# Layer 0 experts of a graph network in a stage of their own, routed two out of four

**Profiler page.** How to read it: one execution, slowest core, us unless ns; L and a number is a source line. 1 busy time by engine, 2 the same in 40 slices (tenths; PEclk the granted TensorE clock), 3 DMA queues, 4 the chain that set the end, 5 groups by cost and what they waited for, 6 DMA issues and landing times. The chain is left out here.

```text
span 5104.6 us, 78287 instructions
## 1 busy us (share of the span) xinstructions
PE 3719.3 (73%) x23846; PEld 3304.4 (65%) x23846; DVE 3073.4 (60%) x6078; ACT 1884.4 (37%) x3206; POOL 3048.6 (60%) x2945
## 2 busy tenths in 40 slices
PE   3656656564799999999999999155565655644994
PEld 3444444443799999999999999144444444424993
DVE  6777777776577777777777777862222222275234
ACT  2000000002577777777777777120000000013552
POOL 1777777772666666666666666027777777702456
PEclk8888888885799999999999999678888888877997
DMA  3222222222222112221222222523333333301776
GB/s 112 55 56 55 55 55 55 55 55 78 52 42 46 41 42 44 42 44 40 44 44 42 40 46 40 207 88 103 104 105 103 103 103 103 100 26 62 213 224 186
DMA packets 225492, 397.13 MB, mean 78 GB/s; under 512 B 65042, under 2 KB 122620, under 8 KB 221500
## 3 DMA queue, kind: packets, MB, share of 16 engines
q0 software_dynamic: 109696, 205.97, 18.0%
q1 hardware_dynamic: 111916, 180.87, 10.8%
q10 hardware_dynamic: 3600, 6.56, 0.4%
HBM read 321.17 MB, written 72.00 MB: 77 GB/s over the span
## 5 line engine op out<-in xcount | busy, mean ns | idle before, releaser
L1435 POOL DMA_INDIRECT rgraph_rows<-t_src,rgraph_stage x1024 | 1190.1, 1162 | 689.3 <-DVE rgraph_val L1509 381.8
L518 POOL DMA_INDIRECT gin_rows<-t_row,gin_stage x832 | 786.5, 945 | 487.5 <-issue 264.6
L1522 DVE TENSOR_TENSOR rgraph_wide<-rgraph_hoth,rgraph_part 128x680 fp32r<-128x680 f32 x1024 | 831.4, 863 | 375.9 <-PE rgraph_sums L1653 351.6
L1653 PE MATMUL rgraph_sums<-rgraph_wide,rgraph_hot 128*128 128x340 f32 x6144 | 1023.3, 322 | 17.0 <-DVE rgraph_wide L1522 13.4
L1653 PEld LDWEIGHTS rgraph_sums<-rgraph_wide,rgraph_hot 128*128 128x128 f32 x6144 | 957.8, 189 | 29.9 <-issue 20.6
L518 POOL DMA_INDIRECT att_rows<-t_msg,att_stage x832 | 785.4, 944 | 269.0 <-issue 266.3
L658 PE MATMUL att_psW<-att_val,att_hot 128*128 128x260 f32 x1664 | 543.9, 498 | 444.8 <-DVE att_val L584 273.5
L658 PE MATMUL gin_psW<-gin_rows,gin_hot 128*128 128x256 f32 x1664 | 540.4, 496 | 437.7 <-DMA gin_rows<-t_row,gin_stage 263.2
L658 PEld LDWEIGHTS att_psW<-att_val,att_hot 128*128 128x128 f32 x1664 | 414.2, 255 | 574.3 <-issue 485.3
L658 PEld LDWEIGHTS gin_psW<-gin_rows,gin_hot 128*128 128x128 f32 x1664 | 417.4, 257 | 560.7 <-issue 477.7
L1564 ACT ACTIVATE rgraph_hot<-rgraph_iota,rout_lo 128x384 fp32r<-128x384 f32 x1024 | 546.2, 604 | 295.0 <-PE rgraph_sums L1653 281.9
(11 more groups left out here) (327 smaller groups left out, 5017.0 us busy)
## 6 DMA issues: line engine op xcount, KB each, us to landing
rgraph_lob<-t_lo SPq DMA_DIRECT2D x128, 256.0 KB, 3.3
ex_held<-e_w SPq DMA_DIRECT2D x118, 256.0 KB, 3.6
t_y<-rgraph_y SPq DMA_DIRECT2D x100, 256.0 KB, 2.4
addex_y<-t_y SPq DMA_DIRECT2D x25, 1024.0 KB, 5.0
rgraph_rows<-t_src,rgraph_stage POOLq DMA_INDIRECT x1024
t_ys<-ex_y SPq DMA_DIRECT2D x59, 256.0 KB, 4.2
att_rows<-t_msg,att_stage POOLq DMA_INDIRECT x832, 2.5
gin_rows<-t_row,gin_stage POOLq DMA_INDIRECT x832, 2.8
```

Of the source, the lines that this page charges most:

```text
L518: pool.indirect_dma_start(out=rows[s][:, t, :], out_offset=None, in_=table, in_offset=bass.IndirectOffsetOnAxis(ap=stage[s][:, t:t + 1], a ...
L1435: pool.indirect_dma_start(out=rows[s][:, t, :], out_offset=None, in_=table_src, in_offset=bass.IndirectOffsetOnAxis(ap=stage[s][:, t:t + 1 ...
L1522: done = nc.vector.tensor_tensor(wide[c % 2][:, p, :, :, :], hoth[:, tiles, :].unsqueeze(3).to_broadcast([P, TC, H3, SC]), part[:, p, tile ...
L1653: done = nc.tensor.matmul(sums[:, b, 0:H3 * SC], hot[:, t, b * P:(b + 1) * P], wide[c % 2][:, p, t - c * TC, :, :].rearrange("p n c -> p ( ...
```

**Starting point.**

- time, median of 3 (lowest to highest): 5105.34 us (5103.24 to 5106.86)
- the profiled execution, time and span: 5106.68 us and 5104.6 us
- busy over the span: PE, DVE, ACT, POOL: 73%, 60%, 37%, 60%
- 1700 to 2300 us, busy of 600 us: PE, DVE, ACT, POOL: 598.0, 450.6, 457.0, 381.0 us, granted clock 1.00
- 3600 to 4200 us (gathers of layer 1), busy of 600 us: PE, POOL: 361.4, 447.6 us, granted clock 0.83
- one mark of `hotT` (L1458, DVE), two a group: 476 ns
- rank reduction of the gates (L316), layer 0 and layer 1: starts at 3234.4 and 4651.2 us

**Reference program.**

```python
h = (x_flat @ W_gat).reshape(M, HEADS, NUM_EXPERTS)
e = leaky_relu(a_src[src] + a_dst[dst], negative_slope=0.2)      # 131072 edges and loops
...                                                              # softmax over the edges of a node
scores = layernorm(agg).reshape(M, HEADS, NUM_EXPERTS).mean(1)   # 4 scores a node
topk_s, topk_i = top_k(scores, 2)
w = softmax(topk_s)
for ei in range(4):
    g = where(topk_i == ei, w, 0.0).sum(-1)
    hh = gelu(x @ W1[ei] + b1[ei])                               # 256 -> 512
    out = out + g[..., None] * (hh @ W2[ei] + b2[ei])            # 512 -> 256
```

**Patch.**

`routing_with_experts` becomes `routing_graph`, without expert work and with two buffers for `hot`. `normalize_project` stores the normalized rows in DRAM. Behind the gates of layer 0 stand the dispatch that layer 1 uses and a new function, `routed_experts`: 55 units of 256 rows, each of one expert. A unit's rows are gathered, turned, multiplied by that expert's matrices (first product in fp32, second in three fp32r passes), stored, and gathered back by node. `add_experts` goes.

```diff
@@ normalize_project
                 wait(act, h_turned, n - 3)
+                if t_h is not None:
+                    if isinstance(n, int):
+                        wait(act, h_stored[k % 4], n // 4 * 16)
+                    else:
+                        act.wait_ge(h_stored[k % 4], (n - k) * 4 + k // 4 * 16)
...
+                if t_h is not None:
+                    sp.wait_ge(h_ready, n + 1)
+                    sp.dma_start(t_h[at(n, P), :], h[k % 4][:, :]).then_inc(h_stored[k % 4], 16)
+                if k % 2 == 1:
+                    rows(n, k)
...
@@ routing_with_experts -> routing_graph
-def routing_with_experts(nc, prefix, table_src, t_lo, tab, src_in, places, bound, gr, AGG, t_hT, t_y,
-                         w1, b1, w2, b2):
+def routing_graph(nc, prefix, table_src, t_lo, tab, src_in, places, bound, gr, AGG):
...
-        hot = m.sb("hot", [P, T, L3], F32R)
+        hot = [m.sb(f"hot{s}", [P, T, L3], F32R) for s in range(2)]
...
+            for s in range(2):
+                body(s, s)
+            with eng.Fori(1, G2 // 2 - 1) as i:
+                for s in range(2):
+                    body(i * 2 + s, s)
+            for s in range(2):
+                body(G2 - 2 + s, s)
...
-            def mark(n, half):
+            def mark(n, s):
+                wait(act, summed, (n - 1) * NC)
+                for t in range(T):
+                    nc.scalar.activation(hot[s][:, t, :], iota[:, :], ACT.Abs,
                                          bias=places.lo[:, at(n * T + t)], scale=-1.0).then_inc(apart_ready, 1)
...
+                for half in range(2):
+                    act.wait_ge(apart_ready, n * T + (half * 4 + 4))
+                    of = hot[s][:, half * 4:half * 4 + 4, :]
+                    nc.scalar.activation(of, of, ACT.Relu, bias=1.0, scale=-1.0).then_inc(hot_ready, 1)
...
-                wait(act, summed, n * NC)
-                mark(n, 1)
-                if j == 0 and not none(i):
-                    act.wait_ge(raw_in, i * 16 + 16)
-                    wait(act, hid_made, i * (EX0 * M0))
-                    nc.scalar.activation(hT[0][:, :, :], raw[:, :, :], ACT.Copy).then_inc(raw_high, 1)
-                if j == 0 and not first(i):
-                    gelu(i - 1, 3)
-                if j in (1, 2, 3) and not none(i):
-                    gelu(i, j - 1)
                 if not last(n):
-                    act.wait_ge(summed, n * NC + 2)
-                    mark(n + 1, 0)
+                    mark(n + 1, 1 - s)
...
-            def hidden(i, e):
...
-                if j == 0:
-                    if not none(i):
-                        hidden(i, 0)
-                    if not first(i):
-                        rows_of(i - 1, 3)
-                elif not none(i):
-                    if j == 1:
-                        hidden(i, 1)
-                    elif j == 2:
-                        rows_of(i, 0)
-                        hidden(i, 2)
-                    elif j == 3:
-                        rows_of(i, 1)
-                    elif j == 4:
-                        hidden(i, 3)
-                        rows_of(i, 2)
 
...
-def add_experts(nc, prefix, X, GT, t_y):
...
@@ new function
+def routed_experts(nc, prefix, X, t_row, t_ys, slot, gsel, ids, eid, ident, w1_in, w2, b1, b2):
+    with ExitStack() as stack:
+        m = Mem(nc, stack, prefix)
+        UH = HB + EX0 - 1
+        UNITS = 2 * UH - 1
+        R = 8
+        Y = 4
+        HELD = 3
+        rows = [m.sb(f"rows{r}", [P, 2, D]) for r in range(R)]
+        hT = [m.sb(f"hT{s}", [P, KD, W]) for s in range(2)]
+        full = m.sb("full", [P, M0, W])
+        hid = [[m.sb(f"hid{s}{k}", [P, M0, W], F32R) for k in range(2)] for s in range(2)]
+        held = [m.sb(f"held{k}", [P, KD, F0]) for k in range(HELD)]
+        y = [m.sb(f"y{s}", [P, 2, D]) for s in range(2)]
+        back = [m.sb(f"back{k}", [P, 2, D]) for k in range(Y)]
+        psT = [m.ps(f"psT{s}", [P, KD, W]) for s in range(2)]
+        psH = [m.ps(f"psH{j}", [P, 512]) for j in range(M0)]
+        psY = [m.ps(f"psY{s}", [P, 2, D]) for s in range(2)]
...
+        block = stack.enter_context(nc.Block())
+        BLOCKS = VB + 1
+        FIRST = UH + R
+        def steps(stages):
+            for u in range(UNITS + 1):
+                for lag, stage in stages:
+                    if 0 <= u - lag < UNITS:
+                        stage(u - lag)
+        def chosen(eng, u):
+            return at(eng.value_load(eid[0:1, u:u + 1], min_val=0, max_val=EX0 - 1))
+        @block.gpsimd
+        def _(pool):
+            def take(u):
+                wait(pool, turned, u - R + 1)
+                for q in range(2):
+                    pool.indirect_dma_start(
+                        out=rows[u % R][:, q, :], out_offset=None, in_=t_row,
+                        in_offset=bass.IndirectOffsetOnAxis(ap=ids[:, 2 * u + q:2 * u + q + 1], axis=0),
+                    ).then_inc(landed[u % R], 16)
+            def take_back(b):
+                if b == 0:
+                    for s in range(2):
+                        pool.wait_ge(y_stored[s], 16 * ((UH + 1 - s) // 2))
+                if b == HB:
+                    for s in range(2):
+                        pool.wait_ge(y_stored[s], 16 * ((UNITS + 1 - s) // 2))
+                wait(pool, added, 2 * (b - Y + 1))
+                for c in range(2):
+                    pool.indirect_dma_start(
+                        out=back[b % Y][:, c, :], out_offset=None, in_=t_ys[b // HB],
+                        in_offset=bass.IndirectOffsetOnAxis(ap=slot[:, b, c:c + 1], axis=0),
+                    ).then_inc(back_in[b % Y], 16)
+            for u in range(UNITS):
+                if u >= FIRST:
+                    take_back(u - FIRST)
+                take(u)
+            for b in range(UNITS - FIRST, BLOCKS):
+                take_back(b)
+        @block.tensor
+        def _(pe):
+            def turn(u):
+                pe.wait_ge(landed[u % R], 32 * (u // R + 1))
+                wait(pe, hT_ready, u - 1)
+                for q in range(2):
+                    for k in range(KD):
+                        last = nc.tensor.transpose(psT[u % 2][:, k, q * P:(q + 1) * P],
+                                                   rows[u % R][:, q, k * P:(k + 1) * P], ident[:, :])
+                last.then_inc(turned, 1)
+            def hidden(u):
+                pe.wait_ge(held_in[u % HELD], 16 * (u // HELD + 1))
+                pe.wait_ge(hT_ready, u + 1)
+                wait(pe, full_ready, u * M0)
+                for j in range(M0):
+                    for k in range(KD):
+                        last = nc.tensor.matmul(psH[j][:, 0:W], held[u % HELD][:, k, j * P:(j + 1) * P],
+                                                hT[u % 2][:, k, :], start=k == 0, stop=k == KD - 1)
+                    last.then_inc(made, 1)
+            def rows_of(u):
+                e = chosen(pe, u)
+                pe.wait_ge(hid_ready, u + 1)
+                wait(pe, y_ready, u - 1)
+                for q in range(2):
+                    for k in range(M0):
+                        for a, b in PASSES:
+                            of = w2[a][:, e, k, :].rearrange("p a c -> p (a c)")
+                            last = nc.tensor.matmul(psY[u % 2][:, q, :], hid[u % 2][b][:, k, q * P:(q + 1) * P], of,
+                                                    start=k == 0 and (a, b) == PASSES[0],
+                                                    stop=k == M0 - 1 and (a, b) == PASSES[-1])
+                last.then_inc(y_made, 1)
+            turn(0)
+            steps(((-1, turn), (0, hidden), (1, rows_of)))
+        @block.scalar
+        def _(act):
+            def turn(u):
+                act.wait_ge(turned, u + 1)
+                wait(act, made, (u - 1) * M0)
+                nc.scalar.activation(hT[u % 2][:, :, :], psT[u % 2][:, :, :], ACT.Copy).then_inc(hT_ready, 1)
+            def gelu(u):
+                e = chosen(act, u)
+                wait(act, hid_ready, u)
+                for j in range(M0):
+                    act.wait_ge(made, u * M0 + (j + 1))
+                    nc.scalar.activation(full[:, j, :], psH[j][:, 0:W], ACT.Gelu,
+                                         bias=b1[:, e, j]).then_inc(full_ready, 1)
+                act.wait_ge(full_ready, u * M0 + M0)
+                wait(act, y_made, u - 1)
+                nc.scalar.activation(hid[u % 2][0][:, :, :], full[:, :, :], ACT.Copy).then_inc(high_ready, 1)
+            turn(0)
+            steps(((-1, turn), (0, gelu)))
+        @block.vector
+        def _(dve):
+            def low(u):
+                dve.wait_ge(high_ready, u + 1)
+                nc.vector.tensor_tensor(hid[u % 2][1][:, :, :], full[:, :, :], hid[u % 2][0][:, :, :],
+                                        ALU.subtract).then_inc(hid_ready, 1)
+            def take_rows(u):
+                e = chosen(dve, u)
+                dve.wait_ge(y_made, u + 1)
```

(193 more changed lines are left out.)

**Outcome.** The edit cost 8.0% of the run time.

| | before | after |
|---|---|---|
| time, median of 4 | 5104.29 us | 5511.08 us |
| lowest to highest | 5100.37 to 5106.86 us | 5505.54 to 5512.78 us |
| span of the profiled execution | 5104.6 us | 5509.8 us |
| granted clock, mean over the span | 0.878 | 0.833 |
| first to last sums of the routing graph | 1337.3 to 3213.0 = 1875.7 us | 1359.1 to 3209.3 = 1850.2 us |

The ratio is 1.0796 (1.0777 to 1.0814): 407 us slower, where 180 us were forecast. First the source view of the sums in the kernel after; it answers to the earlier trace rows. The columns are count, least, median and most duration in ns, then the first and the last start in us; under it stands who waited for these instructions and for how long.

A forecast was written before the change was run, and what follows sets the result against it. TensorE was taken to bound the routing stage before the change, and its loop with VectorE after it. 5105 us - 225 (graph stage) + 416 (new expert stage, net) = 5296 us, taken as 5285, range 5205 to 5350 us.

The forecast's parts named there:

- the duration of a graph group without experts: Routing stage of layer 0: a group falls from 14.65 to 12.9 us, the stage to 1650 us, 225 us less.
- the last two groups of the loop: Routing stage's end, kernel before: read as without expert work, TensorE waiting for VectorE; gave 6.31 and 4.02 us of the group.
- The first projection: Projection ahead of the routing stage: it now stores rows, perhaps 3 us more.
- The order of the loop: Each routing group: first wide chunk, two chunks of sums, pick, chosen product, wide products follow one another, 12.9 us.
- the second buffer for the marks: Routing stage: the second buffer does not touch the loop that sets the group's time; no size given.
- The new expert stage: After layer 0's routing: 54 units at 6.7 us plus 85, 447 us; with dispatch added and adding stage gone, net 416 us.
- The way to the other side: Routing stage: better overlap, VectorE's 10.3 us a group and 0.9 us waits set the pace; stage 1434, kernel 5079 us; faster: 0.07.

**Why the prediction was wrong.**

The direction was forecast rightly, but 5285 us were named and 5511 us measured, outside the range of 5205 to 5350 us.

The main cause of the slowdown is that the experts of layer 0 had been nearly free where they stood, and now are not. They filled TensorE in a stage whose graph work leaves it waiting in every group. Taking them out shortened that stage by 25 us only (1875.7 to 1850.2 us), and the routed expert stage with its dispatch, which nothing hides, cost 496 us (with both left out the changed kernel took 5015 us), against about 85 us for the adding stage that they replace. In the two profiles the sums start 22 us later, the graph stage is 25 us shorter, the stretch up to the next layer's first projected rows 418 us longer, and the rest 9 us shorter, which makes 406 of the 407 us.

**The step that failed** is the duration of a graph group without experts. The forecast said that a group would fall from 14.65 to 12.9 us, 225 us in all; it fell to 14.45 us. The forecast priced TensorE's wait for VectorE and not the clock behind it. In the steady loop TensorE comes out of a wait of 2.8 us in each group, and the 24 sums behind it take 5.4 to 6.8 us where 4.0 are needed: the granted clock was 0.50 to 0.65 over most of these sums and 0.85 over the stage. Filling the wait with 30 matmuls whose results nobody reads brought the clock to 1.00, the group to 12.65 us and the kernel to 5284 us. So 1.8 us a group, 1850.2 - 1618.7 = 231 us in all, were the clock's. The slow sums by themselves come to the same: they take 1.84 us a group more than at full speed.

The forecast had read the sums' speed from the last two groups of the loop in the kernel before, where it said that there was no expert work and that TensorE waited for VectorE. For the first of the two this was misread: the last expert products, 16 matmuls, started at 3190.01 us, took 3.61 us and led straight into its sums, without a wait. The last group did wait, and still ran at full speed, unlike the last group of the changed kernel behind a wait of the same length (before, then after):

```profile
3205.40 7.90 PE L1653 MATMUL rgraph_sums<-rgraph_wide,rgraph_hot 128*128 128x340 f32 x48 [2.14 <-DVE rgraph_wide L1522]
```

```profile
3200.20 9.43 PE L1528 MATMUL rgraph_sums<-rgraph_wide,rgraph_hot 128*128 128x340 f32 x48 [2.15 <-DVE rgraph_wide L1458]
```

So these groups could not show the loop's speed. Why one wait of this length cost nothing and the other 1.5 us stays open; before the first, TensorE had worked almost without a gap for the whole stage. The table of the kernel before had a sign of the risk: the gather stage of layer 1, where TensorE was busy 361 of 600 us, had a granted clock of 0.83.

In the sum, the graph stage is 200 us of the error of 226 us (1650 us forecast, 1850.2 measured): the clock's 231, less 31 as a group at full clock is 12.65 and not 12.9 us long. The first projection is 22 us more. Another 11 us is the step from the forecast's own sum, 5296 us, down to the 5285 named. The rest comes to -7 us.

The Trainium skill, TensorE: Matmul & The Clock Gate, section "HAM oscillation — how this bites in real kernels", describes a loop in which every burst of matmuls starts throttled after a wait and the transition is paid in each iteration. The trace agrees with this: in one group 24 sums take 5.54 us behind a wait of 2.78 us, 3.96 us without one, and no group of the loop escapes it. The waits in the skill's loop are for a DMA and drawn as about 3 to 5 us; here the shorter one of 2.78 us, for VectorE, had the same effect.

**What held.** The order of the loop was right: chosen product, wide chunk, two chunks of sums, pick. At the full clock it gave 12.65 us against 12.9 forecast. Moving only the pick out of it, into the wait, gave 12.06 us a group and 5205 us, 306 us less, with the same work; the wait fell into pieces of about 0.5 and 1.4 us and the clock was 1.00. This takes in both gains, of the clock and of a shorter loop. That the second buffer for the marks (`hot`) does not touch the loop is not shown: it was not tried alone. With it, ScalarE never waits for the sums before a mark.

**The new expert stage** was forecast at 6.7 us a unit and 447 us, and took 6.60 us a unit and 442 us (from the first turn at 3291.5 us to the end of the last addition at 3733.5 us). Between the last sums and the next layer's first projected rows 418 us came in (135.2 to 553.2 us); 416 us were forecast. The unit is all TensorE: 356.83 of 358 us busy at a clock of 0.99.

**The first projection** was said to cost perhaps 3 us more, which the forecast's sum then left out, and cost 22: the first sums start at 1359.1 instead of 1337.3 us. ScalarE is idle for 49.2 us in 23 waits before it writes normalized rows, until a store of earlier ones has landed (1.8 us, median), a wait that was not there before, when it waited 24.0 us for TensorE in the same place. This is read from the trace alone; more buffers were not tried.

**The way to the other side**, a loop that overlaps so well that VectorE sets a pace of 11.2 us a group, did not come: the changed kernel stood at 14.45 us, and even with the pick moved it was 12.06 us.

**What to carry to other kernels.**

Work strewn into an engine's waits can cost little (25 us here for all the experts of a layer, and about 85 us to add their outputs), and it may also keep TensorE at its full clock for the work around it. Even with the pick moved, which made the graph stage 331 us shorter than with the experts in it, the kernel with its separate expert stage stayed 100 us slower than the kernel before. Before such work is taken out, the loop must be priced with the clock that it will have on its own. A stage whose TensorE waits for 2.8 us at a stretch in every iteration, as here, can pay for the wait and again behind it; what helped most here was to put into that wait work that the loop needs anyway. Groups at the end of a loop give the order of the waits, but not the speed that TensorE will have once the wait comes in every group.

**What the runs showed of the hardware.**

- Behind a wait of TensorE of 2.8 us, which came once in each group of 14.45 us here, 24 matmuls took 5.38 to 6.76 us instead of 3.96 in every group (granted clock 0.59, 0.56 and 1.00 in one group; 0.50, 0.50, 0.50 and 0.76 over the 6.6 us behind the wait in another).
- With the pick moved, the sums ran at full speed in all 123 groups whose wait before them was at most 1.75 us, and the granted clock was 1.00. Near 2.1 to 2.5 us the length of the wait alone did not tell: 48 sums took 7.85 us behind 2.44 us and 9.42 us behind 2.46 us in that run, and 7.90 us behind 2.14 us in the kernel before and 9.43 us behind 2.15 us in the changed kernel.
- More work on TensorE made the program faster: 5511 us with none, 5284 us with 2.75 us a group of matmuls whose results nobody reads, and 5450 us even with 4.46 us.
